# One-core graph layer with a top-2 expert block: register loads moved, pads laid in front of the expert lists, float16 low parts on VectorE, sorted-edge groups packed into fewer half steps

**Trace summary.** How to read it: one execution, slowest core, us unless ns; L and a number is a source line. 1 busy time by engine, 2 the same in 40 slices (tenths; PEclk the granted TensorE clock), 3 DMA queues, 4 the chain that set the end, 5 groups by cost and what they waited for, 6 DMA issues and landing times.

```text
span 1776.1 us, 39936 instructions
## 1 busy us (share of the span) xinstructions
PE 1419.0 (80%) x14228; PEld 1190.9 (67%) x14228; DVE 1066.3 (60%) x3950; ACT 711.0 (40%) x1538; POOL 1053.1 (59%) x955
## 2 busy tenths in 40 slices
PE   0279999899878898889898888868561999989990
PEld 0257877778767777777676766757560887777770
DVE  8466665665666676557777877786353444444440
ACT  4533344333434434433333333222120666666660
POOL 5477776667666667457766776667622344444442
PEclk9658999899989998989898898868775999999995
DMA  8466344434444444334444443334734355555546
GB/s 289 148 187 205 102 129 133 125 102 117 127 125 125 125 125 115 100 96 138 143 131 125 134 122 104 99 107 116 235 117 107 75 84 85 84 83 83 83 72 167
DMA packets 136165, 220.58 MB, mean 124 GB/s; under 512 B 27761, under 2 KB 101046, under 8 KB 134688
## 3 DMA queue, kind: packets, MB, share of 16 engines
q0 software_dynamic: 63872, 123.12, 28.8%
q1 hardware_dynamic: 71008, 93.79, 17.7%
q10 hardware_dynamic: 1088, 1.05, 0.4%
HBM read 169.05 MB, written 57.76 MB: 128 GB/s over the span
## 4 chain that ended last, share of the span: by engine, by line
PE 33%; DMA 22%; DVE 21%; issue 7%; POOL 6%; ACT 5%; DVEq 3%; SPq 1%; POOLq 0%
DMA out_rows<-yo,xrows 12%; PE P L1564 10%; PE P L1529 10%; DMA raw<-in_L_ffn_W_dram 7%; POOL out_rows L669 5%; PE P L1512 4%; DVE cone L1065 3%; DVEq L1017 3%; DVE lone L1064 3%; PE P L1474 3%; PE P L1516 2%; POOL ring L624 1%; ACT amat L726 1%; DMA ring<-h_table,idx 1%; PE P L1465 1%
## 5 line engine op out<-in xcount | busy, mean ns | idle before, releaser
L624 POOL DMA_INDIRECT ring<-h_table,idx x728 | 717.2, 985 | 364.8 <-issue 214.4
L726 ACT ACTIVATE amat<-P 128x300 f16<-128x300 f32 (+3 forms) x608 | 240.8, 428 | 689.6 <-PE P L1516 680.6
L1529 PE MATMUL P<-hs,amat 128*126 128x256 f16 (+4 forms) x2646 | 339.7, 287 | 0.0
L1512 PE MATMUL P<-cone,lone 128*128 128x294 f16 (+3 forms) x840 | 219.9, 297 | 119.9 <-DVE cone L1065 75.4
L1529 PEld LDWEIGHTS P<-hs,amat 128*126 128x126 f16 (+4 forms) x2646 | 308.6, 142 | 5.1
L669 POOL DMA_INDIRECT out_rows<-yo,xrows x112 | 177.9, 1588 | 217.1 <-DMA out_rows<-yo,xrows 160.3
L1065 DVE TENSOR_SCALAR cone<-iota,comb 128x294 f16<-128x294 f16 (+3 forms) x840 | 257.4, 309 | 0.0
L1064 DVE TENSOR_SCALAR lone<-iota,slo 128x128 f16<-128x128 f16 x840 | 220.8, 263 | 3.6 <-PE P L1512 3.1
L1512 PEld LDWEIGHTS P<-cone,lone 128*128 128x128 f16 x840 | 77.1, 100 | 158.4 <-issue 78.9
L633 POOL DMA_INDIRECT expert_rows<-xrow,slots x100 | 122.4, 1224 | 81.5 <-DVE slots L1194 52.2
L1742 PE MATMUL P<-xh,w_all 128*128 128x256 f16 x896 | 158.1, 274 | 8.0 <-issue 8.0
(11 more groups left out here) (229 smaller groups left out, 2726.7 us busy)
## 6 DMA issues: line engine op xcount, KB each, us to landing
raw<-in_L_ffn_W_dram SPq DMA_DIRECT2D x32, 512.0 KB
xrows<-expert_rows SPq DMA_DIRECT2D x56, 257.0 KB, 2.8
ring<-h_table,idx POOLq DMA_INDIRECT x728
w_parts<-parts SPq DMA_DIRECT2D x16, 512.0 KB
w_all<-w_parts SPq DMA_DIRECT2D x8, 1024.0 KB, 21.0
h_in<-h_table SPq DMA_DIRECT2D x25, 250.0 KB
x<-in_x_dram SPq DMA_DIRECT2D x25, 250.0 KB
out_rows<-x SPq DMA_DIRECT2D x25, 250.0 KB
```

What stands on the lines that cost most here:

```text
L624: nc.gpsimd.indirect_dma_start(out=ring[:, r, j, :], out_offset=None, in_=h_dram, in_offset=bass.IndirectOffsetOnAxis(ap=idx[:, slot, g * ...
L726: nc.scalar.activation(amat[:, b % 2, :, s * aw:(s + 1) * aw], P[2 + g % 2][:, 0:HIS * aw].rearrange("p (h w) -> p h w", w=aw), ACT.Copy). ...
L1512: nc.tensor.matmul(to[:, 0:HI * aw], lone[:, seq % BUFS, :], cone[:, seq % BUFS, 0:HI * aw], start=(n == 0), stop=(n == k - 1)).then_inc(a ...
L1529: nc.tensor.matmul(to, amat[:, b % 2, hi, 0:used], hs[:, hi, part * D:(part + 1) * D], start=(hi == 0 and part == 0), stop=False)
```

**Timings so far.**

- median of three runs: 1784.4 us (1776.28 to 1786.96)
- the profiled execution: 1778.0 us, span 1776.1 us
- busy: TensorE, VectorE, GpSimd, ScalarE: 1419.0, 1066.3, 1053.1, 711.0 us
- granted TensorE clock, mean: 0.879
- TensorE busy, 150 to 400 us, 400 to 800, 800 to 1150: 231.26 of 250, 349.55 of 400, 304.37 of 350 us
- TensorE, VectorE busy, 1150 to 1230 us: 62.12 and 67.98 of 80 us
- TensorE, VectorE busy, 1230 to 1310 us: 54.37 and 32.45 of 80 us
- one gather on GpSimd (728), one scatter (100): 985 ns, 1224 ns
- last slots of the last tile, end: 1350.6 us

**Computes.**

```python
def reference(x, src, dst, edge_type_16, relvectors, w_ih, w_hh, b_ih, b_hh, Wg, bg, W1, b1, W2, b2):
    # x [6250, 256]; 200000 edges, dst sorted; 16 relations; 8 experts, hidden 512, top 2
    h = layernorm(x)
    msg = h[src] + relvectors[edge_type_16]
    red = segment_sum(msg, dst, 6250)
    x = x + gru_cell(red, h)                      # gates r, z, n with 256 x 768 weights
    t = layernorm(x)
    mask = one_hot(top_k(t @ Wg + bg, 2)).sum()
    y = gelu(t @ W1[e] + b1[e]) @ W2[e] + b2[e]   # for each of the 8 experts
    return x + sum_e(mask[e] * y[e])
```

**Modification.** It has six parts.

1. The head's groups end 8 half steps sooner (`FREE_FROM`); the order and the starts of the tiles follow from the same plan.
2. Pad rows are written at the front of each list ahead of the main part, the lists begin 256 rows later, and blocks are cut from the end of each list. The eight pad transfers behind the table go; the table is worked out by other formulas; the transfer of `b2bc` follows the second block's rows, and only the first result waits for it.
3. The low parts of the table rows are subtracted on VectorE instead of GpSimd, in another order with the statistics; the bases of the windows and the transposes of the targets come last.
4. The relation vectors are loaded early, to another place in SBUF.
5. The registers of step n+1 are loaded at the end of the odd half step before it, ahead of the residual, instead of at the start of its even half step.
6. A raw weight block is loaded right after the one before is stored, instead of in the next tile.

```diff
-FREE_FROM = HALVES - 14
+FREE_FROM = HALVES - 22
...
-    rows = np.concatenate([RS * np.arange(NE), np.tril(np.ones((NE, NE))).ravel(), np.arange(BLOCKS)]).astype(np.float32)
+    rows = np.concatenate([RS * np.arange(NE) + TB, np.tril(np.ones((NE, NE))).ravel(), np.arange(BLOCKS)]).astype(np.float32)
...
-        rel_rest = rT[:, :, :].rearrange("p k t -> p (k t)")[0:R, 0:D]
+        rel_raw, rel_rest = comb[0:R, 0:D], slo[0:R, 0:D]
 
...
             sp.dma_start(bias_rows[32:38, :], b_ih.rearrange("(m p) -> m p", p=128)).then_inc(s_wnat, 16)
             sp.dma_start(bias_rows[38:44, :], b_hh.rearrange("(m p) -> m p", p=128)).then_inc(s_wnat, 16)
+            sp.dma_start(rel_raw, rel).then_inc(s_rel, 16)
             sp.dma_start(wg[:, :, :], Wg.rearrange("(k p) e -> p k e", p=128)).then_inc(s_weights, 16)
...
                     sp.dma_start(h_dram[128 * LN_ROWS:N, :], hs[0:LN_REST, HI - 1, :]).then_inc(s_hst[c], 16)
-                if c == 3:
-                    sp.wait_ge(s_base, 1)
-                    sp.dma_start(base_dram.rearrange("(r p c) -> p r c", r=RT, p=128), place[:, :, :]).then_inc(s_based, 16)
-
-            sp.dma_start(rel_raw, rel).then_inc(s_rel, 16)
+
+            sp.wait_ge(s_base, 1)
+            sp.dma_start(base_dram.rearrange("(r p c) -> p r c", r=RT, p=128), place[:, :, :]).then_inc(s_based, 16)
             sp.wait_ge(s_based, 16)
             for first, end, k, aw, size, c in zone_batches():
                 zone = base_dram[GC * first:GC * end].rearrange("(c g k) -> g c k", g=size, k=k)
...
             table_whole(sp)
             sp.dma_start(xs_dram[NE * RS:NE * RS + TB, :].rearrange("(j p) q -> p j q", p=128),
                          pads).then_inc(s_init, 16)
+            for e in range(NE):
+                sp.dma_start(xs_dram[e * RS:e * RS + TB, :].rearrange("(j p) q -> p j q", p=128), pads).then_inc(s_init, 16)
             sp.dma_start(out_dram[N:N + PADS, :].rearrange("(j p) d -> p j d", p=128), pads[:, :, 0:D]).then_inc(s_init, 16)
...
                 job = i - 1
-                if 0 <= job < WJOBS:
-                    if job:
-                        sp.wait_ge(w_low, job)
-                    else:
-                        sp.wait_ge(w_maxed, WJOBS)
-                    load_raw(job)
+                if job == 0:
+                    sp.wait_ge(w_maxed, WJOBS)
+                    load_raw(0)
                 if i == FREE_TILE:
...
                     half = (job // NE) * 2 * WCH
                     sp.dma_start(w_dram[job % NE][:, half:half + 2 * WCH],
                                  parts[:, :, :].rearrange("p a n -> p (a n)")).then_inc(w_stored, 16)
+                    if job + 1 < WJOBS:
+                        load_raw(job + 1)
                 if i + 1 < TILES:
                     sp.wait_ge(x2n_ready, i + 1)
                     sp.wait_ge(x_stored, 16 * (i + 1))
                     sp.dma_start(x1[:, :, :], node_rows(x, i + 1)).then_inc(x_loaded, 16)
 
             sp.wait_ge(tab_ready, 1)
-            for e in range(0, NE, 2):
...
-                sp.dma_start(xs_dram[ds(at, TB), :].rearrange("(j p) q -> p j q", p=128),
-                             pads).then_inc(pads_written, 16)
-            sp.dma_start(b2bc[:, :, :].rearrange("p e d -> p (e d)"),
-                         b2.rearrange("e d -> (e d)").rearrange("(a n) -> a n", a=1).to_broadcast([128, NE * D])).then_inc(late_loaded, 16)
             for n in range(2):
                 sp.wait_ge(scattered[n], 64 * ((TILES + 1 - n) // 2))
-            sp.wait_ge(pads_written, 16 * NE)
-            sp.wait_ge(s_init, 32)
+            sp.wait_ge(s_init, 16 * (NE + 2))
             sp.wait_ge(x_stored, 16 * TILES)
             for b in range(BLOCKS):
                 if b >= XR:
                     sp.wait_ge(y_added, 32 * (b - XR + 1))
                 at = sp.value_load(tab[0:1, b:b + 1], min_val=0, max_val=NE * RS)
                 sp.dma_start(xrows[:, b % XR, :, :], xs_dram[ds(at, TB), :].rearrange("(j p) q -> p j q", p=128)).then_inc(x_in[b % XR], 16)
+                if b == 1:
+                    sp.dma_start(b2bc[:, :, :].rearrange("p e d -> p (e d)"),
+                                 b2.rearrange("e d -> (e d)").rearrange("(a n) -> a n", a=1).to_broadcast([128, NE * D])).then_inc(late_loaded, 16)
...
             nc.gpsimd.memset(ones[:, :], 1.0).then_inc(s_ones, 1)
-            for c in range(LN_CH + 1):
-                np_, nj = chunk_rows(c)
-                pool.wait_ge(s_part1, c + 1)
-                at = hs[0:np_, c * LN_J:c * LN_J + nj, :]
-                nc.gpsimd.tensor_tensor(at[:, :, D:PD], xc[0:np_, c % XB, 0:nj, :], at[:, :, 0:D], ALU.subtract).then_inc(s_rest1, 1)
-                if c < 2:
-                    pool.wait_ge(s_nat[c + 1], 16 * 3)
-                    nc.gpsimd.tensor_copy(nat[:, c + 1, :, :], nat_i[:, c + 1, :, :]).then_inc(s_natf, 1)
+            for c in range(2):
+                pool.wait_ge(s_nat[c + 1], 16 * 3)
+                nc.gpsimd.tensor_copy(nat[:, c + 1, :, :], nat_i[:, c + 1, :, :]).then_inc(s_natf, 1)
...
                 act.wait_ge(s_ln_coef, c + 1)
                 for j in range(nj):
                     ins = nc.scalar.activation(xc[0:np_, c % XB, j, :], xc[0:np_, c % XB, j, :], ACT.Identity,
                                                bias=nmr[0:np_, c % 2, j:j + 1], scale=rstd[0:np_, c % 2, j:j + 1])
                 ins.then_inc(s_ln_h, 1)
+                if c < LN_CH:
+                    roots(c + 1)
                 act.wait_ge(s_ln_h, c + 1)
                 if c == LN_CH:
                     act.wait_ge(s_head, 1)
                 nc.scalar.activation(hs[0:np_, c * LN_J:c * LN_J + nj, 0:D], xc[0:np_, c % XB, 0:nj, :], ACT.Copy).then_inc(s_part1, 1)
-                if c in (3, 4):
+                if c in (2, 3):
                     for r in range(RT):
                         out_table((c - 2) * RT + r)
...
-            act.wait_ge(tab_ready, 1)
-            for e in range(1, NE, 2):
-                at = act.value_load(tab[0:1, 2 * BLOCKS + e:2 * BLOCKS + e + 1], min_val=0, max_val=NE * RS - TB)
-                act.dma_start(xs_dram[ds(at, TB), :].rearrange("(j p) q -> p j q", p=128), pads).then_inc(pads_written, 16)
...
+            def rest(c):
+                np_, nj = chunk_rows(c)
+                dve.wait_ge(s_part1, c + 1)
+                at = hs[0:np_, c * LN_J:c * LN_J + nj, :]
+                nc.vector.tensor_tensor(at[:, :, D:PD], xc[0:np_, c % XB, 0:nj, :], at[:, :, 0:D], ALU.subtract).then_inc(s_rest1, 1)
+
...
                 dve.wait_ge(s_nat[0], 16 * 3)
                 link(nc.vector.tensor_copy(nat[:, 0, :, :], nat_i[:, 0, :, :]))
                 nc.vector.tensor_reduce(cmax_, chunks, AX, ALU.max)
+
...
                 for r in range(RT):
                     g = min(128, GROUPS - r * 128)
-                    dve.wait_ge(s_tr, r + 1)
...
             statistics(1)
             coefficients(0)
-            between = {0: edge_windows, 1: bases, 3: targets}
-            for c in range(LN_CH + 1):
-                if c + 2 <= LN_CH:
-                    statistics(c + 2)
-                if c + 1 <= LN_CH:
-                    coefficients(c + 1)
-                if c in between:
-                    between[c]()
+            statistics(2)
+            coefficients(1)
+            statistics(3)
+            coefficients(2)
+            rest(0)
+            edge_windows()
+            rest(1)
+            coefficients(3)
+            statistics(4)
+            rest(2)
+            coefficients(4)
+            statistics(5)
+            coefficients(5)
+            rest(3)
+            first_targets()
+            statistics(6)
+            coefficients(6)
+            rest(4)
+            rest(5)
+            rest(6)
+            bases()
+            targets()
...
                 head_keys()
+                find_places(0)
                 for h in range(ENDS):
                     n, s = divmod(h, 2)
                     if s == 0 and n < NS:
-                        find_places(n)
                         if n + 1 < NS:
                             build(n + 1)
                         if n + LEAD < NS:
...
                     for g in mine[len(mine) // 2:]:
                         head_build(g)
+                    if s == 1 and n + 1 < NS:
+                        find_places(n + 1)
                     if h + 2 in ADDED_AT:
                         low_sums(ADDED_AT.index(h + 2))
...
-                after(nc.vector.tensor_tensor(len_[:, :, :], le[:, :, :], n_b.unsqueeze(1).to_broadcast(shape), ALU.mult))
-                of, before, live, rest, row, which = [brow[:, n, :] for n in range(6)]
+                of, before, past, rest, row, which = [brow[:, n, :] for n in range(6)]
+                step = nb[:, 3 * NE:4 * NE]
+                nc.vector.memset(step, 0.0)
                 nc.vector.tensor_reduce(of, le[:, :, :], AX, ALU.add)
```

(81 more changed lines are left out.)

**Estimate beforehand.** Three successive stages were taken to add their gains, with TensorE busy near 90% in the main part; 13 + 7 + 4 + 5 = 29 us off 1784.4 gave 1756 us, range 1738 to 1774.

**Outcome.** The edit saved 5.2% of the run time.

| | before | after |
|---|---|---|
| median | 1785.68 us (1776.28 to 1790.56, 4 runs) | 1692.22 us (1690.93 to 1692.37, 4 runs) |
| ratio after to before | | 0.9481, 95% interval 0.9441 to 0.9521 |
| span of the profiled execution | 1776.1 us | 1690.5 us |
| granted TensorE clock, mean | 0.879 | 0.893 |

What follows compares the result with a forecast made beforehand.

Steps and rivals of the forecast that it cites:

- the credit for these loads: Main part: register loads moved ahead of the residual partly fall where VectorE waits for TensorE anyway; 7 us gained.
- cost the same: Main part: register loads of the places, issued earlier, were to take as long as before, only partly hidden.
- The second mis-sized term: Main part: raw blocks coming sooner end up to 23.2 us of ScalarE's waits, worth perhaps 4 us.
- The denser head: Main part: head groups packed 5% denser; last tile starts some two half steps sooner; net 5 us gained.
- The feared lengthening: Main part, strongest way to the other side: denser head lengthens each of 160 half steps by 0.2 us.
- The pads: Between block table and first block's rows: four SyncE pad transfers with their register loads go; 13 us gained.
- The first part: Relation vectors' 6.16 us leave the chain, but VectorE gets seven subtractions and early pads share queues; counted 0.

**Why the prediction was wrong.**

The prediction was 1756 us with a range of 1738 to 1774; measured were 1692.22. It had the direction and the places right, but two terms of its sum were far too small.

**The main cause of the 93 us: VectorE's register loads no longer stand exposed.** Moved alone, on the kernel before, they took 37 us off (1779.33 to 1742.26); put back in the changed kernel they cost 53 us (1745.09 against 1692.22). VectorE's waits before the one-hots fell from 74.3 to 8.0 us. The second cause is the raw weight blocks, loaded earlier, with 24 us.

**The step that failed first** was the credit for these loads. The prediction read a wait of 60.9 us before the one-hots of 41 steps and counted 7 us, since TensorE was busy near 90% and VectorE's stalls would partly fall where it waits for TensorE anyway. The busy share was read as a limit, and it was not one. Between steps 20 and 60 TensorE had 495.6 us of work in 566 us. It stood for the other 70.4 us: 34.3 us on ScalarE's evictions of the head's counts and 27.4 us on VectorE's head builds. With the register loads moved alone, the waits for head builds in this stretch were 12.4 us, and over all gathered steps 45.4 instead of 75.4 us.

A term for the clock was missing as well. In the same stretch, with the loads moved alone, the same matmuls (5143 against 5149) were busy for 482.1 instead of 495.6 us, at a mean granted clock of 0.93 instead of 0.90. Of the 25 us that this stretch gained, 13.5 were this, and 11.5 were idle time. The clock was higher in each of the traces with less idle time than the kernel before, up to 0.96 in the changed kernel, but no run changes the clock by itself.

The loads were also said to "cost the same" when moved. They took 95.3 us in all before, 73.6 with the move alone and 72.7 in the changed kernel. The prediction had no such shortening, and no run shows its cause. The rest is cover: behind head builds that are already released the loads run while VectorE works off its queue, whereas behind the second norm the queue was empty after 0.8 us and VectorE stood for 3.18 us.

The Trainium skill, page "Advanced Engine Details and Errata", section "Engine Queue Depths", gives VectorE a queue of 8 instructions on trn2. By that page eight builds at 0.17 us from start to start, as in the trace, would cover about 1.4 us of loading, an estimate. The trace agrees in kind and shows more cover than that: in one pair of loads that took 2.2 us, ten VectorE instructions started after the first load had begun, two of them stretched to 0.64 and 0.55 us, and VectorE stood for only 0.1 us.

**The second mis-sized term** was the raw weight blocks: 4 us were counted for ScalarE's waits of 23.2 us. Alone, on the kernel before, loading them right after the store took 24 us off (1779.33 to 1755.35); undone in the changed kernel it cost 24 us (1716.14 against 1692.22). ScalarE is busy only 40% of the span, which made its waits look cheap. But it evicts the head's counts in order, and TensorE has two banks for them: around ScalarE's longest wait, 6.58 us, TensorE stood for 8.60 and VectorE for 10.91 us. With the raw blocks moved alone, TensorE's waits for these evictions fell from 42.4 to 21.5 us. So waits on an engine that is mostly idle cost about their whole length here, as that engine hands work to a full one.

**The denser head** was counted at 5 us net and was worth 10 (1702.62 us with it undone). By the changed kernel's trace against that one, 6 us came ahead of the last step and 6 behind it, where the last tile starts two half steps sooner, by the kernel's plan at 185 instead of 187. The feared lengthening by 0.2 us a half step did come at first: the 40 half steps of the first 20 steps took 238.0 us with the denser head and 230.8 without (238.0 to 244.5 us in the three traces with it, 226.0 to 233.8 in the five without). The 70 steps behind them took 13.3 us less, which more than made up for it.

**The pads** were right: 13 us forecast, 14.2 measured between the last slots and the first rows on TensorE. No run has this part by itself, but the stretch was 26.5 to 27.4 us in the four kernels without it and 12.6 to 12.8 us in the four with it.

**The first part** (everything before the first sums of a gathered step) was counted at 0 and gave 5.5 us: the sums of step 0 begin at 89.9 us, not 95.4 (89.6 to 90.2 us in the four traces with this part, 95.0 to 95.6 in the four without). The relation vectors' transfer left the chain, and VectorE, which had been waiting there, took on the seven subtractions (60.7 us busy in the first 95 us before, 68.7 in the first 90 after). Which of the two weighs more was not taken apart.

The effects of the two large parts add: together on the kernel before they took 62 us off (1783.58 to 1721.97). With pads 14, head 10 and the first part 5.5 the sum is 91.5 us, against 93 measured.

That the register loads cost 53 us undone but bring only 37 alone is not due to the raw blocks: with these already moved, the loads still bring 33 us (1755.35 to 1721.97). What is left is the denser head. The changed kernel with the loads put back took 1745.09 us, only 10 us less than the kernel before with the raw blocks moved (1755.35), although it also has the new pads (14) and the first part (5.5). So with the loads exposed the denser head seems to have cost some 9 us, where with the loads moved it brings 10. This is a reading, not shown: each of these differences is uncertain by about 10 us, and no run has the denser head on the kernel before.

**What to carry to other kernels.**

An engine busy for 90% of a stage is not thereby its limit: look whether its idle 10% is made of waits for an engine that waits for something else, and do not discount such a wait because the share is high. Put a register load behind instructions that are already released, not behind one that waits, so that the queue covers it; look too at what else the change makes denser, since the two may act on each other. A transfer that an in-order engine waits for should be issued as soon as its buffer is free, also where that engine is half idle, if a full engine depends on what it does next.

**What the runs showed of the hardware.**

A VectorE register load from SBUF took 0.30 us at best and 2.19 us at worst in the trace of before, and the 182 of them 95.3 us in sum. The Trainium skill, page "DMA: Bandwidth & Descriptors", section "Latency and other measured facts", gives `tensor_load` a floor of about 600 ns; here the median was 0.30 us, and the measurement decides.

The granted clock was higher where TensorE stalled less: 0.90 between steps 20 and 60 of the kernel before and 0.96 after, while the matmuls grew from 5149 to 5278 and their busy time did not grow. From 150 us to the sums of step 90 the clock was at its lower level for 252.8 us before, 203.0 us with the register loads alone moved, 239.8 us with the raw blocks alone, and 186.9 us with all. With the loads moved alone, 13.5 of the 25 us that steps 20 to 60 gained were shorter busy time of the same matmuls. So a stall may cost more than its length, though no run separates the clock from the stalls.
